# Cross attention and gated feed-forward on one core: the probabilities turned by DMA instead of TensorE

## The diff under test

The probabilities of a head are split in SBUF right after the exponentials, into p_parts (high and low part side by side, three buffers). One transposing DMA on SyncE's queue turns all six 128x128 blocks into pt, from which the values product reads, three ticks after the scores instead of two. The transposes on TensorE into pt_ps are gone. Of the twelve stack DMAs, six go out from ScalarE's queue, and they are spread over two ticks, one and two ticks later than before. Weight loads on SyncE's queue come one tick later in the steps over whole pairs. The layer norm's parts at the end of a step move by a part or two.

```diff
-LAG_T, LAG_V = 1, 2
+LAG_V = 3
+PT = 3
...
-Y_STATS = {(18, 2): 0, (19, 2): 1, (33, 2): 2, (34, 0): 3}
-Y_MOMENTS = {(20, 0): 0, (34, 0): 1}
+Y_STATS = {(18, 2): 0, (19, 2): 1, (34, 1): 2, (34, 2): 3}
+Y_MOMENTS = {(20, 0): 0, (34, 2): 1}
 Y_RSTD = Y_MOMENTS
-Y_NORM = {(30, 1): 0, (32, 1): 1, (34, 2): 2, (35, 1): 3}
-Y_TURNED = {(31, 0): 0, (33, 0): 1, (35, 1): 2, (36, 0): 3}
+Y_NORM = {(30, 1): 0, (32, 1): 1, (35, 0): 2, (35, 2): 3}
+Y_TURNED = {(31, 0): 0, (33, 0): 1, (35, 2): 2, (36, 1): 3}
...
-        probs = sb("probs", [P, 2, 3 * P])
-        pt_hi = sb("pt_hi", [P, 2, 3 * P], F16)
-        pt_lo = sb("pt_lo", [P, 2, 3 * P], F16)
+        probs = sb("probs", [P, 2, 3 * P])
+        p_parts = sb("p_parts", [P, PT, 2, 3 * P], F16)
+        pt = sb("pt", [P, PT, 6, P], F16)
...
+        def fill_from(engine, i, g, j):
+            for r, parts in enumerate((slice(0, 3, 2), slice(0, 4, 3), slice(1, 3, 1))):
+                engine.dma_start(stacks[HD * r:HD * r + HD, g % 2, j, :, :].bitcast(F32),
+                                 split[HD * j:HD * j + HD, parts, :].bitcast(F32)).then_inc(stack_loaded[g % 2][j], 16)
...
+            def turn_probs(i, t):
+                n = heads(i, t)
+                sp.wait_ge(p_lo_done, n + 1)
+                if n >= PT:
+                    sp.wait_ge(pv_done, n - PT + 1)
+                sp.dma_start_transpose(pt[:, n % PT], p_parts[:, n % PT].rearrange("p a n -> p (a n)")
+                                       ).then_inc(pt_loaded[n % PT], 16)
...
             def attention(i, t, step):
+                if t - 1 in step.heads:
+                    turn_probs(i, t - 1)
...
-                if fill_at(t, step) is not None and not direct(i, fill_at(t, step)):
-                    fill_stack(i, fill_at(t, step))
+                if filled_at(i, t - 1, step) is not None:
+                    fill_stack(i, filled_at(i, t - 1, step))
+                if filled_at(i, t - 2, step) is not None:
+                    fill_from(sp, i, filled_at(i, t - 2, step), 1)
...
             def run(i, step, before):
+                late = 1 if step in (SECOND, LAST) else 2
...
-                    feed_forward(i, t - 1, step)
-                feed_forward(i, TICKS - 1, step)
+                    if t >= late:
+                        feed_forward(i, t - late, step)
+                for t in range(TICKS - late, TICKS):
+                    feed_forward(i, t, step)
...
-            def turn_probs(i, t):
-
-                pe.wait_ge(exp_done, 2 * heads(i, t) + 2)
-                if not none(heads(i, t)):
-                    pe.wait_ge(pt_lo_done, heads(i, t))
-                for n in range(3):
-                    mm = pe.transpose(pt_ps[:, n * P:(n + 1) * P], probs[:, t % 2, n * P:(n + 1) * P], ident[:])
-                mm.then_inc(pt_done, 1)
...
-                pe.wait_ge(pt_lo_done, heads(i, t) + 1)
+                pe.wait_ge(pt_loaded[heads(i, t) % PT], turns(heads(i, t)))
...
-                                           part[:, t % 2, b * P:(b + 1) * P],
+                                           pt[:, heads(i, t) % PT, 3 * part + b],
...
-                        if part == 1 and t - LAG_T in step.heads:
-                            turn_probs(i, t - LAG_T)
-                        if part == 2 and t - LAG_V in step.heads:
+                        if part == 1 and t - LAG_V in step.heads:
                             values(i, t - LAG_V)
...
             def split_probs_lo(i, t):
-                dve.wait_ge(pt_hi_done, heads(i, t) + 1)
-                dve.scalar_tensor_tensor(out=pt_lo[:, t % 2, :], in0=pt_ps[:, 0:3 * P], scalar=P_SCALE,
-                                         in1=pt_hi[:, t % 2, :], op0=ALU.mult, op1=ALU.subtract
-                                         ).then_inc(pt_lo_done, 1)
+                dve.wait_ge(p_hi_done, heads(i, t) + 1)
+                dve.scalar_tensor_tensor(out=p_parts[:, heads(i, t) % PT, 1, :], in0=probs[:, t % 2], scalar=P_SCALE,
+                                         in1=p_parts[:, heads(i, t) % PT, 0, :], op0=ALU.mult, op1=ALU.subtract
+                                         ).then_inc(p_lo_done, 1)
...
+                act.activation(p_parts[:, n % PT, 0, :], probs[:, t % 2], ACT.Copy, scale=P_SCALE
+                               ).then_inc(p_hi_done, 1)
...
+                        if part == 2 and filled_at(i, t - 1, step) is not None:
+                            fill_stack(i, filled_at(i, t - 1, step))
+                        if part == 2 and filled_at(i, t - 2, step) is not None:
+                            fill_from(act, i, filled_at(i, t - 2, step), 3)
...
-    nc = bacc.Bacc("TRN2", target_bir_lowering=False, num_devices=1)
+    nc = bacc.Bacc("TRN2", target_bir_lowering=False, num_devices=1,
+                   dynamic_dma_scratch_size=1024)
```

More of the change, by code:

```diff
@@ L210, in build @@
         stack_loaded = [[sem(f"stack_loaded{b}{j}") for j in range(4)] for b in range(2)]
-        scores_done, pt_done, pv_done, turned = sem("scores_done"), sem("pt_done"), sem("pv_done"), sem("turned")
+        pt_loaded = [sem(f"pt_loaded{n}") for n in range(PT)]
+        scores_done, pv_done, turned = sem("scores_done"), sem("pv_done"), sem("turned")
         gate_done, up_done, down_done = sem("gate_done"), sem("up_done"), sem("down_done")
-        masked, pt_lo_done, pv_reduced = sem("masked"), sem("pt_lo_done"), sem("pv_reduced")
+        masked, p_lo_done, pv_reduced = sem("masked"), sem("p_lo_done"), sem("pv_reduced")
         quotient_done, heads_scaled, x_att_added = sem("quotient_done"), sem("heads_scaled"), sem("x_att_added")
@@ L222, in build @@
         gate_free, up_free, down_free = sem("gate_free"), sem("up_free"), sem("down_free")
-        exp_done, pt_hi_done, turn_hi_done = sem("exp_done"), sem("pt_hi_done"), sem("turn_hi_done")
+        exp_done, p_hi_done, turn_hi_done = sem("exp_done"), sem("p_hi_done"), sem("turn_hi_done")
         tanh_done, h_hi_done = sem("tanh_done"), sem("h_hi_done")
@@ L245, in heads, with turns @@
             return H_PAIR * i + t - HEADS
+        def turns(n):
+            return 16 * (n // PT + 1)
         def fills(i, g):
@@ L291, in fill_at, with filled_at @@
                 return t // 4 + 1
+        def filled_at(i, t, step):
+            g = fill_at(t, step)
+            return None if g is None or direct(i, g) else g
         def fill_use(i, g):
@@ L395, in fill_stack @@
                     sp.wait_ge(scores_done, heads(i, 4 * (g - 1)))
[L396 to L399, removed]
+                fill_from(sp, i, g, 0)
             def load_gu(i, j, step):
@@ L575, in values @@
                     for n, (b, keys) in enumerate(blocks):
-                        for part in (pt_hi, pt_lo):
+                        for part in range(2):
                             mm = pe.matmul(pv_ps[:, tile * 3 * VP:(tile + 1) * 3 * VP],
-                                           part[:, t % 2, b * P:(b + 1) * P],
+                                           pt[:, heads(i, t) % PT, 3 * part + b],
                                            v_parts[:, keys, t % HEADS].rearrange("p a v -> p (a v)"),
-                                           start=(n == 0 and part is pt_hi),
-                                           stop=(n == len(blocks) - 1 and part is pt_lo))
+                                           start=(n == 0 and part == 0),
+                                           stop=(n == len(blocks) - 1 and part == 1))
                 mm.then_inc(pv_done, 1)
@@ L728, in mask_scores @@
                 if not none(heads(i, t) - 1):
-                    dve.wait_ge(pt_done, heads(i, t) - 1)
+                    dve.wait_ge(p_lo_done, heads(i, t) - 1)
                 dve.sem_inc(dve_passed, 1)
@@ L835, in run @@
                             split_qk_lo(i, fill_at(t, step))
-                        if part == (2 if step.fed else 1) and t - LAG_T in step.heads:
-                            split_probs_lo(i, t - LAG_T)
+                        if part == 2 and t in step.heads:
+                            split_probs_lo(i, t)
                         for j in gates_ended(t, part, step):
                             gated(i, j, step)
-                        if part == 2 and t - LAG_V in step.heads:
+                        if part == 1 and t - LAG_V in step.heads:
                             collect_head(i, t - LAG_V)
@@ L915, in split_qk_hi, with fill_stack @@
                                ).then_inc(turn_hi_done, 1)
+            def fill_stack(i, g):
+                act.wait_ge(turn_lo_done, fill_use(i, g) + 1)
+                if not none(fills(i, g - 1)):
+                    act.wait_ge(scores_done, heads(i, 4 * (g - 1)))
+                fill_from(act, i, g, 2)
             def split_y_hi(i, tile, step):
@@ L926, in split_probs_hi @@
             def split_probs_hi(i, t):
[L927 to L932, removed]
+                n = heads(i, t)
+                act.wait_ge(exp_done, 2 * n + 2)
+                if n >= PT:
```

(6 more changed lines are left out.)

## What the kernel has to compute

```python
# x, ctx: (16, 256, 512) f32; 16 heads of 32; the hidden layer has 2048 units
def xattn(q, kv):                       # per batch and head
    scores = einsum('bhqd,bhkd->bhqk', q, kv) * 32 ** -0.5
    scores = where(k_index > q_index, -inf, scores)
    return softmax(scores) @ kv

def ffn(x):
    return (silu(x @ w_gate.T) * (x @ w_up.T)) @ w_down.T

x = x + xattn(layernorm(x), ctx)
x = x + ffn(layernorm(x))
```

## The kernel as it stood

| | |
|---|---|
| median of 3 runs | 1479.05 us (1478.34 to 1484.25) |
| the profiled execution | 1483.65 us, span 1481.5 us |
| TensorE busy | 1407.0 us (95%) |
| VectorE busy | 1027.1 us (69%) |
| GpSimd busy | 758.7 us (51%) |
| ScalarE busy | 559.6 us (38%) |
| DMA queue of SyncE | 44.4% of 16 engines |

### Profiler output for the unedited kernel

One profiled execution on the slowest core, in us unless ns is written; L12 is line 12 of the kernel. 1 busy time (PEld: TensorE's weight loads), 2 busy tenths in 40 slices (PEclk: granted clock), 3 DMA queues, 4 the chain that ended last, 5 costly groups with the idle time before them and its releaser, 6 DMA issues.

```text
span 1481.5 us, 24585 instructions
## 1 busy us (share of the span) xinstructions
PE 1407.0 (95%) x8256; PEld 1144.8 (77%) x8256; DVE 1027.1 (69%) x2618; ACT 559.6 (38%) x1229; POOL 758.7 (51%) x453
## 2 busy tenths in 40 slices
PE   6798879999999999999999999999999999999998
PEld 5687767777777877787777787787777787778787
DVE  5779967777587766778667776777667776664466
ACT  5445424433344423443244433344244442431111
POOL 1156644554554554464555455445545555546555
PEclk9999989999999999999999999999999999999999
DMA  7675636353453435434363444635354353532363
GB/s 256 220 222 156 177 117 191 105 155 104 136 185 114 145 103 186 144 118 143 103 207 109 142 134 134 179 110 156 93 179 147 114 154 99 185 99 85 107 206 114
DMA packets 103306, 216.06 MB, mean 146 GB/s; under 512 B 16656, under 2 KB 47376, under 8 KB 102288
## 3 DMA queue, kind: packets, MB, share of 16 engines
q1 hardware_dynamic: 99728, 201.92, 44.4%
q10 hardware_dynamic: 3456, 12.58, 2.4%
HBM read 150.99 MB, written 8.39 MB: 108 GB/s over the span
## 4 chain that ended last, share of the span: by engine, by line
PE 66%; DVE 10%; issue 7%; DMA 6%; POOL 6%; SPq 5%; ACT 1%; DVEq 0%; POOLq 0%; ACTq 0%
PE down_ps L618 18%; PE up_ps L635 16%; PE gate_ps L635 16%; PE pt_ps L563 4%; DMA gu_raw<-gu_dram 4%; SPq L398 4%; PE pv_ps L577 3%; POOL gu_lo L1044 3%; PE score_ps L553 3%; DMA out_dram<-x_ffn 2%; DVE y_in L723 2%; PE turn_ps L526 2%; POOL dn_lo L1050 2%; DVE x_in L697 2%; PE score_ps L547 1%
## 5 line engine op out<-in xcount | busy, mean ns | idle before, releaser
L1044 POOL TENSOR_TENSOR gu_lo<-gu_raw,gu_hi 128x1024 fp32r<-128x1024 f32 x121 | 292.5, 2417 | 185.1 <-DMA gu_raw<-gu_dram 184.3
L1036 POOL TENSOR_TENSOR h_lo<-h_full,h_hi 128x512 fp32r<-128x512 f32 (+1 forms) x144 | 180.5, 1254 | 205.8 <-ACT h_hi L960 204.9
L931 ACT ACTIVATE pt_hi<-pt_ps 128x384 f16<-128x384 f32 x256 | 125.2, 489 | 316.7 <-PE pt_ps L563 315.1
L635 PE MATMUL gate_ps<-yt_hi,gu_hi 128*128 128x512 f32 (+1 forms) x576 | 218.3, 379 | 14.6 <-POOL gu_lo L1044 7.2
L1050 POOL TENSOR_TENSOR dn_lo<-dn_raw,dn_hi 128x1024 fp32r<-128x1024 f32 x72 | 173.3, 2407 | 106.5 <-PE down_ps L618 99.8
L734 DVE CUSTOM_DVE_ANT_0 probs<-score_ps,mask 128x128 f32<-128x128 f32 (+1 forms) x512 | 161.5, 352 | 90.0 <-PE score_ps L553 83.3
L635 PE MATMUL gate_ps<-yt_lo,gu_hi 128*128 128x512 f32 (+1 forms) x576 | 220.7, 383 | 0.0
L635 PE MATMUL gate_ps<-yt_hi,gu_lo 128*128 128x512 f32 (+1 forms) x576 | 220.2, 382 | 0.0
L635 PE MATMUL up_ps<-yt_lo,gu_hi 128*128 128x512 f32 (+1 forms) x576 | 220.1, 382 | 0.0
L635 PE MATMUL up_ps<-yt_hi,gu_lo 128*128 128x512 f32 (+1 forms) x576 | 219.8, 382 | 0.0
L635 PE MATMUL up_ps<-yt_hi,gu_hi 128*128 128x512 f32 (+1 forms) x576 | 215.8, 375 | 3.9 <-DVE h_full L795 3.9
(11 more groups left out here) (97 smaller groups left out, 2462.3 us busy)
## 6 DMA issues: line engine op xcount, KB each, us to landing
gu_raw<-gu_dram SPq DMA_DIRECT2D x128, 512.0 KB, 3.5
stacks<-split SPq DMA_DIRECT2D x720, 64.0 KB, 2.0
dn_raw<-dn_dram SPq DMA_DIRECT2D x72, 512.0 KB, 3.6
x_in<-x_dram SPq DMA_DIRECT2D x16, 512.0 KB, 5.2
ctx_in<-ctx_dram SPq DMA_DIRECT2D x16, 512.0 KB, 7.4
out_dram<-x_ffn SPq DMA_DIRECT2D x30, 256.0 KB, 4.4
x_att<-x_dram SPq DMA_DIRECT2D x7, 1024.0 KB, 6.0
x_ffn<-x_att SPq DMA_DIRECT2D x7, 1024.0 KB, 4.9
```

The source lines that it names most:

```text
L635: mm = pe.matmul((gate_ps, up_ps)[u][:, columns(step)], gu_lo[:, a % 2, u, k] if term == 2 else gu_hi[:, a, u, k], (yt_lo if term == 1 els ...
L931: act.activation(pt_hi[:, t % 2, :], pt_ps[:, 0:3 * P], ACT.Copy, scale=P_SCALE).then_inc(pt_hi_done, 1)
L1036: pool.tensor_tensor(h_lo[:, j % per, columns(step)], h_full[:, j % 2, columns(step)], h_hi[:, j % per, columns(step)].bitcast(F32), ALU.s ...
L1044: pool.tensor_tensor(gu_lo[:, j % 2].rearrange("p u k n -> p (u k n)"), raw, gu_hi[:, j].bitcast(F32).rearrange("p u k n -> p (u k n)"), A ...
```

## A guess before measuring

The prediction took TensorE to bound the middle of the kernel. From 1479 us it took 82 us for the removed transposes and added 9 us for delays, giving 1406 us, range 1385 to 1445 us.

## Timing with the edit

Change in run time: +5.8%.

The changed kernel takes 1566.90 us (median of 4 runs, 1558.01 to 1570.56) against 1478.69 us for the kernel before (1477.34 to 1484.25): a ratio of 1.058 (1.0528 to 1.0632), slower by about 86 us. The forecast was 1406 us, with a range of 1385 to 1445 us.

A forecast was written before the change was run, and what follows sets the result against it.

The forecast's parts named there:

- A transpose removed comes off in full, 0.34 us per head, 82 us.: TensorE, mid-kernel: removing three transposes per head saves about 0.34 us on each of about 240 heads, 82 us in all.
- The bound: Middle of the kernel: TensorE sets the pace, busy 195.86 of 200 us at a granted clock of 1.00.
- ScalarE and VectorE keep their two splits, now from SBUF, 0.49 and 0.55 us each; both have room.: Probability splits per head: reading SBUF, they stay at 0.49 us (ScalarE) and 0.55 us (VectorE), with room on both.
- As a copy it would land in 2 to 3.5 us, and the values product comes some 10 us after the issue.: Transposing transfer, 192 KB per head: lands in 2 to 3.5 us, values product about two ticks, some 10 us, after issue.
- The rival of the forecast: Transposing transfer priced by small blocks, holding the queue 6 us per head: kernel near 1700 us; slower by over 0.5%: 0.19.
- I take off 6 to 10 us for a slower first stage, a late y tile, and late values.: Deduction from the gain, 6 to 10 us: slower first stage, late y tile per pair, values waiting for weights or transfers.
- The late y tiles that the forecast worried about: End of each pair: a y tile comes late, one part of the 6 to 10 us taken off the gain.

## Review

### Why the prediction was wrong

**The main cause.** TensorE got less work, but what feeds it came later, for two reasons of about equal size, the landing of the transfers and the stalls of VectorE's low split, and a third, the rearranged schedule, ate the gain. In the sum, against the kernel before: taking the transposes from TensorE gives 50 us; the rearranged schedule takes these 50 us back, 30 of them through the longer lag of the values product with the y tiles' later places; the transposing transfers cost 36 to 45 us; and VectorE's stalls on the low split cost 40 to 49 us, both together 85 us. That makes the 86 us. The two ranges are from runs that removed one of the two with the other present or absent, as ratios to the kernel before run beside them: 1566.9 us with both, 1532.2 without the transfers, 1530.5 with the split's operand from PSUM, 1484.4 with neither.

**"A transpose removed comes off in full, 0.34 us per head, 82 us."** The bound was named rightly, TensorE at 98% in the middle, and so was the price of the work: with the transposes of 240 heads left out of the kernel before and nothing else moved, TensorE was busy 77 us less, 0.32 us per head. What failed is "in full". The kernel took 1434 us, 50 us less or 0.21 us per head, because TensorE, now faster, idled 28 us more: gate products waited 21.3 us for low weights from GpSimd instead of 7.2, down products 10.4 us for VectorE instead of 1.6, and the turning of the inputs 16.7 us instead of 12.5.

**"ScalarE and VectorE keep their two splits, now from SBUF, 0.49 and 0.55 us each; both have room."** This step failed: the sum had no term for it. The high split took 0.52 us, near what was said. The low split took 912 ns instead of 553, because with both operands in SBUF it mostly stalls beside GpSimd: 552 ns on average alone, 1521 ns when GpSimd covered it by more than half, and GpSimd is busy half of the time. VectorE had room on average (69% busy), but it works in order, and behind the stalled split stand the gate's product and the next mask, on which TensorE waited 28 us instead of 6.7 and 16 us instead of 7.4. With the operand taken from PSUM the split took 553 ns again, with the GpSimd work unchanged, and the kernel 40 us less.

**"As a copy it would land in 2 to 3.5 us, and the values product comes some 10 us after the issue."** The landing took 4.1 us in the median, 14.7 at most, and the values product came 9.2 us after the issue in the median, near what was said. The slack wasn't there where it mattered, though. SyncE's queue issues in order. At the start of each pair it stands until the stores of the last pair have landed, so the first head's transfer, ready at 785.9 us in one such step, went out at 793.7 and landed at 800.3, and TensorE stood 4.4 us for it. Seven such stops make 27 us. In the first stage, where weights fill the DMA engines, there were waits up to 7.9 us. All ten such waits sum up to 39.6 us. The transfers also took 1.57 us of all 16 DMA engines per head (0.65 as a plain copy), and stack transfers landed in 3.0 and 3.5 us, where they took 2.6 us with the transfers left out. The rival of the forecast, transfers that take 6 us of the queue per head and 1700 us in all, was wrong too: a transfer's issue took 1.25 us in the median, and the kernel 1566.9 us.

**"I take off 6 to 10 us for a slower first stage, a late y tile, and late values."** This was far too small. The part up to the first store, the first two steps, already took 242.4 us instead of 214.7; without the transfers and the stalls it took 215.4, so 27 of these 28 us are theirs. The late y tiles that the forecast worried about cost nothing when they alone were moved in the kernel before without its transposes (a ratio of 0.9658 against 0.9661). What did cost was, as far as the runs tell, the longer lag of the values product that the transfers need: with the transfers and the stalls gone, putting the values back to two ticks behind the scores, in the third part of the tick, and the y tiles to their old places, brought 1484 us down to 1448. The moved stack transfers and weight loads, and the tick of the low split, changed nothing that could be measured as a gain when put back (1482 and 1489 us).

**What no term of the forecast held: the clock.** After 4.4 us of standing TensorE's products started 0.43 us apart instead of 0.23 for 3 us, at a granted clock of 0.50, and all seven such stops had a stretch at the lower level in them or right behind them. The mean granted clock fell from 0.993 to 0.962. Part of that low clock fell into time in which TensorE waited anyway, so it isn't a term of its own to be added to the others, but with the transfers and stalls removed it came back to 0.983, and with the values in their old place to 0.991.

**What stays open.** Why the values' longer lag costs 30 us isn't shown, and that it is the lag alone, without the y tiles' places, is argued from a kernel with the old lag. In the kernel with neither transfers nor stalls ScalarE's high split waited for the values product of three heads before (21 times, 9.4 us), which it doesn't do with the shorter lag; the changed kernel waits there for the landing instead (18.1 us), so some of the 30 us may belong to that wait. 21 us remain between the kernel with the old lag (1448 us) and the kernel before without its transposes (1434 us on its chip; ratios 0.9804 and 0.9661), and their cause is open. In the profiled executions the two differ by 12 us, and all of it lies before the first store (223.0 against 210.4 us); the steps over whole pairs behind it are equally long (166.6 and 166.7 us). The transfer's cost was not split with confidence into traffic and turning.

### What to carry to other kernels

Before work is moved from a full engine to a "free" one, ask of each instruction left behind whether its operands change place: an instruction of VectorE that had one operand in PSUM and now reads both from SBUF may stall beside GpSimd, and its time alone doesn't show it. A transfer put into a chain that was all engines is as late as the worst wait ahead of it in its in-order queue, not as its median landing; look at the seams between stages, where queues wait for stores. And keep apart what a removed instruction frees on its engine and what comes off the time: here the gap in the time line priced the work well (82 us, 77 measured), but 28 us of it turned into longer waits for other engines, and 50 us came off.

### What the runs showed of the hardware that was not expected

- The low split of 128x384 elements took 552 ns with GpSimd idle and up to 2774 ns with GpSimd subtracting weights, only with both operands in SBUF; with one in PSUM it took 533 to 560 ns, whatever GpSimd did. Another instruction that works only on SBUF, with one large operand and two scalars per partition, showed the same in the kernel before: the norm of x_in took 540 ns on average alone and 1528 ns when GpSimd covered it by more than half.
- A transposing transfer of 192 KB within SBUF held SyncE's queue for 1249 ns and moved in 800 packets more per head (204,802 more in all for 256 heads than in the kernels without transfers), where a plain copy of the same bytes held it 516 ns, with 144 packets more per head (36,866).
